# Row statistics moved to ScalarE, a stack read brought forward, and weight splitting moved to later turns and halved, in a one-core attention and mixture-of-experts kernel

## The chip, the cores and the metric

The kernel runs on one core of a Trainium2 chip. Its time is the device time of one execution in microseconds (us). The core has TensorE (PE in the profile, with its weight loads as PEld), VectorE (DVE), ScalarE (ACT), GpSimd (POOL) and SyncE (SP), which run their own instruction streams and meet at semaphores. Transfers issued by SP and by POOL are carried out by the core's 16 DMA engines.

## The reference, cut to what matters

```python
# x: (8, 256, 512), ctx: (8, 256, 128); 32 query heads, 8 key/value heads of width 16
def layernorm(x): return (x - mean(x)) / sqrt(var(x) + 1e-5)
q = layernorm(x); k = v = ctx
scores = einsum('bkgsd,bktd->bkgst', q, k) / 4
x = x + einsum('bkgst,bktd->bkgsd', softmax(scores), v)
h = layernorm(x)
# 8 experts, the best 2 per token, hidden 352; a shared expert, hidden 704
routed = sum over the 2 best e of comb[e] * ((silu(h @ w_gate[e]) * (h @ w_up[e])) @ w_down[e])
shared = (silu(h @ sw_gate) * (h @ sw_up)) @ sw_down
x = x + routed + shared
```

All tensors are float32. The 2048 tokens are 16 tiles of 128 rows, two tiles a batch.

## The kernel before, in words

The kernel has three blocks: attention (`attention`, up to about 305 us), a feed-forward block that does the shared expert for tiles 0 to 7 and all routed tiles (up to about 688 us), and a second feed-forward block for tiles 8 to 15. Engines start a new block together.

**Attention.** Queries and keys are held as three bfloat16 terms each, so that their product keeps float32 accuracy. They are written to memory (`q_scr`, `k_scr`) and read back in another layout as a stack (`read_stack`: `q_stack`, 768 KB, and `k_stack`, 192 KB, in two halves of heads a batch). Scores are computed twice: once to find each row's maximum (`score_for_max`, L882; L929 for batch 0), reduced by VectorE (L609; L614 for batch 0), and once transposed, with the maximum as two more rows of the stack, for the exponentials (`score`, L895), which ScalarE computes (L533). `weigh` (L908) multiplies them with the values. The maxima are split in two bfloat16 terms (`split_max`, L626 and L628), turned by PE (L855), copied (L639) and sent by SP into the stack (`send_max`, L323).

The work runs in eight turns, one a batch, of 16 slots each. Turn n computes the exponential scores of batch n, the maxima of batch n + 1 and, in chosen slots (`JOBS`), prepares the queries and keys of batch n + 2: `query_0` in slot 1, `query_1` in slot 3, `key` in slot 4. The order on every engine is the order of its program; nothing is planned at run time. PE's order in a slot is `score`, half of `score_for_max`, `weigh`, the other half, and the job.

**Ahead of turn 0.** Batches 0 and 1 are prepared, the statistics of tiles 0 to 7 are computed, and batch 0's maxima are found. SP's order is: write batch 0, read its stack, write batch 1, send batch 0's first maxima (`send_max(0, 0, 0)`), read both halves of batch 1's stack. VectorE, after the last maxima of batch 0, runs `split_max(0, 0, 1)` and then `bn_stats` of tiles 8 to 15 (L706); the aggregation (L715) and the steps of the inverse square root (`late_step`) follow, spread over turn 0 from slot 4 on. POOL needs them in turn 1 (`late_rstd`, `normalize`).

**Shared weights.** Each weight is used as a high float32r part and a low part. `Splitter` loads a piece twice (`load_high`, L1048, 704 KB a piece for gate and up, 512 and 192 KB for down; `load_stage`, L1051) and POOL subtracts (`subtract`, L1056). The shared expert has eight pieces, held in order; the stage has two places, so loading piece k + 2 follows the subtraction of piece k. Before the change POOL loads and subtracts pieces 0 and 1 ahead of turn 0, after waiting for batch 1's parts (`parts_written`), and loads 2 and 3; it does 2 and 3 in turn 5, 4 and 5 in turn 6, and 6 and 7 in turn 7. The stage is used again by the router in turn 7 (`router_copy`, slot 13), which waits for all eight. The second block splits the eight experts' weights with the same `Splitter`: expert 0 while PE starts on the shared expert, the rest as buffers come free.

**SP's order in turn n**: second maxima of batch n, context of batch n + 2 (L339), queries and keys of n + 2 to memory, first half of the stack of n + 2, first maxima of n + 1 (L323), second half of the stack. PE waits for the context in the `key` job (L850, slot 4). **POOL's order in turn n**: split queries (L379) and keys of n + 2, normalize n + 3, values of n + 1 (L408), two `add_out` (L418, L420) of batch n - 1, shared weights, two `add_out` of batch n.

Of the kernel before, what the change touches and what calls it, by code (L numbers as in the profile page):

```python
# [9 lines left out]
F32 = mybir.dt.float32  # L10
# [4 lines left out]
ALU = mybir.AluOpType  # L15
# [4 lines left out]
B, S, E = 8, 256, 512  # L20
# [82 lines left out]
SPLIT_TURNS = (5, 6, 7)  # L103
# [17 lines left out]
)  # L121
FIRST_JOBS = (("key", 0), ("query_0", 0), ("query_1", 0), ("query_0", 1), ("query_1", 1), ("key", 1))
# [29 lines left out]
def attention(nc, x_res, ident, ident_bf, ln2, x, ctx512, q_scr, k_scr, xg, sh, sl, shared_src, gate_w, exps, zero, cleared):  # L152
# [8 lines left out]
    with ExitStack() as ctx:  # L161
# [84 lines left out]
        first_scored, first_taken = sem("first_scored"), sem("first_taken")  # L246
        max_split = sem("max_split")
# [31 lines left out]
        def _(sp):  # L279
# [46 lines left out]
            for b in range(2):  # L326
                write_parts(b, b)
                if b == 1:
                    send_max(0, 0, 0)
                for half in range(2):  # L330
                    read_stack(b, b, half)

# [25 lines left out]
        def _(pool):  # L358
# [71 lines left out]
            def shared_weights(n):  # L430

                first = 2 * SPLIT_TURNS.index(n) + 2 if n else 0
                for k in (first, first + 1):
                    splitter.subtract(k, pieces[k], sh[:, k // PIECES], sl[:, k // PIECES])
                    if k + 2 < SETS * PIECES:
                        splitter.load_high(k + 2, pieces[k + 2], sh[:, (k + 2) // PIECES])
                        splitter.load_stage(k + 2, pieces[k + 2])
# [8 lines left out]
            pool.wait_ge(parts_written, 96 * 2)  # L446
            for k in range(2):
                splitter.load_high(k, pieces[k], sh[:, 0])
                splitter.load_stage(k, pieces[k])
            shared_weights(0)  # L450

            def turn(b, n):
                if n + 2 < B:
                    split_queries(b + 2, n + 2, 0)
                    split_queries(b + 2, n + 2, 1)
                    split_keys(b + 2, n + 2)
                if n + 3 < B:
                    for st in range(ST):
                        normalize(b + 3, n + 3, st)
                if n + 1 < B:  # L460
                    values(b + 1, n + 1)
                if n == B - 1:

                    shared_weights(n)
                if n >= 1:
                    for st in range(ST):
                        add_out(b - 1, n - 1, 1, st)
                if n in SPLIT_TURNS[:-1]:
                    shared_weights(n)
                for st in range(ST):  # L470
                    add_out(b, n, 0, st)
            each_batch(pool, turn)
# [4 lines left out]
        def _(act):  # L477
# [22 lines left out]

            def job(slot, b, n):
# [7 lines left out]

            for name, b in FIRST_JOBS:  # L510
                if name == "key":
                    key_high(b, b)
                else:
                    query_high(b, b, int(name[-1]))

# [36 lines left out]
        def _(dve):  # L552
# [145 lines left out]
            def late_step(i):  # L698

                late = slice(4 * ST, NT)  # L700
# [3 lines left out]

            for t in range(4 * ST, NT):
                nc.vector.bn_stats(stats[:, t], x_res[:, t]).then_inc(ln_step, 1)  # L706
                done[0] += 1

            def late_statistics(slot):

                i = slot - (2 * KV - RSQRT_STEPS)
                if i == 0:
                    dve.wait_ge(ln_step, done[0])
                    for t in range(4 * ST, NT):
                        nc.vector.bn_aggr(mean_var[:, t], stats[:, t]).then_inc(ln_step, 1)  # L715
                        done[0] += 1
# [313 lines left out]
class Splitter:  # L1030
# [22 lines left out]
    def subtract(self, k, piece, high, low):  # L1053
        self.pool.wait_ge(self.high_loaded[k % PIECES], 16 * (k // PIECES) + 16)
        self.pool.wait_ge(self.stage_loaded[k % 2], 16 * (k // 2) + 16)
        self.nc.gpsimd.tensor_tensor(self.part(low, piece), self.staged(k, piece), self.part(high, piece).bitcast(F32),  # L1056
                                     ALU.subtract).then_inc(self.split, 1)
# [694 lines left out]
```

## Time and profile before

| | |
|---|---|
| three runs | 803.09, 803.21, 806.18 us (median 803.21) |
| profiled execution | 806.61 us, span 804.9 us from first to last instruction |
| PE busy | 731.8 us (91%) |
| DVE busy | 463.2 us (58%) |
| ACT busy | 282.9 us (35%) |
| POOL busy | 337.3 us (42%) |
| mean granted TensorE clock | 0.984 |

A row of the timeline has the start in us from the span's start, the duration, the engine, the line, the operation, what it writes and reads, its shape, how many instructions were merged, and in brackets the idle time before it with what ended it. "issue" there means that the profile shows nothing waited for. Where the profile says that a transfer took a time to land, that is from its issue to its arrival.

### The profile page before, as it was taken

Reading aid. Unit: us, or ns where it says so; the run is one execution under the profiler, and the core shown is the slowest. Engines: PE = TensorE matmul, PEld = TensorE weight load, DVE = VectorE, ACT = ScalarE, POOL = GpSimd, SP = SyncE. Lnnn points to the kernel's source line nnn. Section 1 sums busy time; section 2 is a strip of 40 time slices with the busy share of each in tenths; the row PEclk is TensorE's granted clock in tenths of the full one; section 3 lists DMA queues with packets and bytes.
Section 4 is the critical chain, followed back from the end, with each engine's and each line's share of the span. In section 5 each row is a group of like instructions: output and inputs, shape, how many; then the busy total and the mean of one; then the engine's idle time right before and its main releaser. Section 6 shows DMA issues by size and latency. Waiting matters only on the chain. (4 is left out here: it accounts for less than half of the span.)

```text
span 804.9 us, 17661 instructions
## 1 busy us (share of the span) xinstructions
PE 731.8 (91%) x5932; PEld 578.4 (72%) x5933; DVE 463.2 (58%) x931; ACT 282.9 (35%) x430; POOL 337.3 (42%) x355
## 2 busy tenths in 40 slices
PE   1569999999999977899999999999999999799996
PEld 1224555555555446799999999999999998699995
DVE  6998888888889863743433333333333333255554
ACT  1015777777766742122212222222222221111120
POOL 3355356546546424523672266357072500222221
PEclk9999999999999988999999999999999999899999
DMA  8894474565595965621444567768386421234333
GB/s 307 209 297 128 103 194 138 138 147 147 155 244 169 261 171 180 215 79 81 165 159 136 154 219 222 235 205 260 112 243 197 154 78 40 79 99 127 120 124 105
DMA packets 115484, 132.75 MB, mean 165 GB/s; under 512 B 6032, under 2 KB 88464, under 8 KB 115440
## 3 DMA queue, kind: packets, MB, share of 16 engines
q1 hardware_dynamic: 90000, 72.12, 31.4%
q0 software_dynamic: 25440, 60.04, 24.5%
q8 instruction: 28, 0.46, 0.2%
q14 instruction: 16, 0.13, 0.1%
HBM read 82.85 MB, written 49.02 MB: 164 GB/s over the span
## 5 line engine op out<-in xcount | busy, mean ns | idle before, releaser
L609 DVE TENSOR_REDUCE maxes<-ps_max 128x2 f32<-128x512 f32 x224 | 148.1, 683 | 18.5 <-PE ps_max L882 16.4
L533 ACT ACTIVATE probs<-ps_score 128x1024 f32<-128x1024 f32 x128 | 131.0, 1025 | 69.5 <-PE ps_score L895 68.8
L1459 DVE TENSOR_TENSOR hiddena<-ps_ua,gateda 128x352 f32<-128x352 f32 x55 | 28.8, 524 | 174.4 <-ACT gateda L1416 174.4
L882 PE MATMUL ps_max<-k_stack,q_stack 96*32 96x256 bf16 (+1 forms) x1096 | 90.5, 277 | 7.6 <-DVE maxes L609 4.1
L882 PEld LDWEIGHTS ps_max<-k_stack,q_stack 96*32 96x32 bf16 (+1 forms) x1096 | 41.9, 97 | 71.5 <-DVE maxes L609 30.4
L1056 POOL TENSOR_TENSOR w_lowa<-stagea,w_higha 128x1408 fp32r<-128x1408 f32 (+2 forms) x32 | 81.4, 2544 | 25.0 <-DMA w_higha<-in_L_ffn_w_gate_dram 23.3
L1416 ACT ACTIVATE gateda<-ps_ga 128x352 f32<-128x352 f32 x55 | 25.6, 465 | 182.6 <-PE ps_ua L1592 182.6
L908 PE MATMUL ps_out<-probs,v_aug 128*32 128x256 f32 x1024 | 81.1, 388 | 7.5 <-ACT out_t L526 7.4
L895 PE MATMUL ps_score<-q_stack,k_stack 98*32 98x512 bf16 (+1 forms) x616 | 79.8, 387 | 2.2 <-DVE maxes L614 1.4
L1420 ACT ACTIVATE h_higha<-ps_ha 128x384 fp32r<-128x384 f32 x55 | 27.1, 492 | 105.2 <-PE ps_ha L1601 105.2
L1392 POOL DMA_INDIRECT y_inb<-y_sorted,slots x32 | 30.4, 949 | 74.9 <-DVE resultb L1497 69.4
L1592 PE MATMUL ps_ga<-w_higha,x_higha 128*128 x156 | 53.7, 344 | 0.0
L1610 PE MATMUL ps_ya<-w_higha,h_higha 128*128 (+1 forms) x117 | 49.7, 424 | 1.6 <-DVE h_lowa L1463 1.4
L1592 PE MATMUL ps_ua<-w_higha,x_higha 128*128 x156 | 50.3, 323 | 0.0
L1592 PE MATMUL ps_ga<-w_higha,x_lowa 128*128 x156 | 50.3, 322 | 0.0
L1592 PE MATMUL ps_ua<-w_higha,x_lowa 128*128 x156 | 50.3, 322 | 0.0
L1592 PE MATMUL ps_ga<-w_lowa,x_higha 128*128 x156 | 50.2, 322 | 0.0
L1592 PE MATMUL ps_ua<-w_lowa,x_higha 128*128 x156 | 50.0, 321 | 0.0
L1547 DVE COPY to_sorta<-ps_ya 128x512 f32<-128x512 f32 x39 | 27.0, 692 | 34.3 <-PE ps_ya L1610 34.3
L418 POOL TENSOR_TENSOR out_raw<-out_raw,rden 128x256 f32<-128x256 f32 x32 | 20.2, 632 | 63.0 <-DVE rden L645 62.9
L1610 PE MATMUL ps_ya<-w_higha,h_lowa 128*128 (+1 forms) x117 | 46.1, 394 | 0.0
L1610 PE MATMUL ps_ya<-w_lowa,h_higha 128*128 (+1 forms) x117 | 46.0, 393 | 0.0
(225 smaller groups left out, 1712.5 us busy)
## 6 DMA issues: line engine op xcount, KB each, us to landing
q_stack<-q_scr SPq DMA_DIRECT2D x16, 768.0 KB, 6.1
x_sorted<-zero SPq DMA_DIRECT2D x8, 1280.0 KB, 11.8
x_ina<-x_sorted SPq DMA_DIRECT2D x39, 256.0 KB, 3.0
y_sorted<-to_sorta SPq DMA_DIRECT2D x39, 256.0 KB, 2.4
q_scr<-q_part SPq DMA_DIRECT2D x8, 768.0 KB, 3.6
stagea<-in_L_ffn_w_gate_dram POOLq DMA_DIRECT2D x8, 704.0 KB, 4.8
stagea<-in_L_ffn_w_up_dram POOLq DMA_DIRECT2D x8, 704.0 KB, 5.5
w_higha<-in_L_ffn_w_gate_dram POOLq DMA_DIRECT2D x8, 704.0 KB, 5.8
```

The source lines that it names most:

```text
L533: nc.scalar.activation(probs[:, k % 2, tc], ps_score[:, tc], ACT.Exp, scale=SCALE).then_inc(exp_done, 1)
L609: nc.vector.tensor_reduce(maxes[:, k // HALF, st, h:h + 2], ps_max[:, pair], AX_X, ALU.max).then_inc(max_taken, 1)
L882: last = nc.tensor.matmul(ps_max[strip, pair, j], q_stack[0:ROWS, n % 2, G * k + 2 * pair + j, st * P + strip.start:st * P + strip.stop], ...
L895: last = nc.tensor.matmul(ps_score[strip, tc, 2 * pair:2 * pair + 2, :], k_stack[:, n % 2, k, tc * P + strip.start:tc * P + strip.stop], q ...
L908: last = nc.tensor.matmul(ps_out[32 * j:32 * j + 32, k % 2, :], v_aug[:, n % 2, tc, k, :], probs[:, k % 2, tc, j, :], start=(tc == 0), sto ...
L1056: self.nc.gpsimd.tensor_tensor(self.part(low, piece), self.staged(k, piece), self.part(high, piece).bitcast(F32), ALU.subtract).then_inc(s ...
L1392: pool.indirect_dma_start(out=y_in[:, par, j], out_offset=None, in_=y[:, :], in_offset=bass.IndirectOffsetOnAxis(ap=slots[:, j, t:t + 1], ...
L1420: nc.scalar.activation(h_high[:], ps_h[:], ACT.Copy).then_inc(h_high_ready, 1)
L1459: nc.vector.tensor_tensor(hidden[:, 0:HID], ps_u[:, 0:HID], gated[:], ALU.mult).then_inc(hidden_ready, 1)
L1547: nc.vector.tensor_copy(y_out[:, ni % 2], ps_y[:]).then_inc(y_read, 1)
L1592: last = nc.tensor.matmul(bank[:, 0:HID], x_part[:, c], w_part(P, cols), start=(c == 0 and k == 0), stop=(c == EC - 1 and k == 2))
L1610: last = nc.tensor.matmul(ps_y[:], h_part[0:rows, c], w_part(rows, cols), start=(first and c == 0 and k == 0), stop=(final and c == HC - 1 ...
```

## The change

ScalarE computes the mean and the sum of squared deviations of tiles 8 to 15 ahead of turn 0, with accumulating `Copy` and `Square` activations into the otherwise idle `out_t`; one VectorE instruction in slot 4 of turn 0 divides the sums, in place of eight `bn_stats` and eight `bn_aggr`. SP reads the first half of batch 1's stack before it sends batch 0's first maxima. POOL does no shared weights ahead of turn 0: pieces 0 and 1 are loaded at the start of turn 5 and subtracted where 2 and 3 were, and 2 and 3 are subtracted at the end of turn 5. Every subtraction with more than one chunk is two instructions; this holds for the experts' weights too.

```diff
-SPLIT_TURNS = (5, 6, 7)
+SPLIT_TURNS = {5: (0, 1, 2, 3), 6: (4, 5), 7: (6, 7)}
+LATE_TILE = 8
...
             for b in range(2):
                 write_parts(b, b)
-                if b == 1:
-                    send_max(0, 0, 0)
                 for half in range(2):
                     read_stack(b, b, half)
+                    if b == 1 and half == 0:
+                        send_max(0, 0, 0)
...
-            def shared_weights(n):
-                first = 2 * SPLIT_TURNS.index(n) + 2 if n else 0
-                for k in (first, first + 1):
+            def shared_weights(some):
+                for k in some:
...
-            pool.wait_ge(parts_written, 96 * 2)
-            for k in range(2):
-                splitter.load_high(k, pieces[k], sh[:, 0])
-                splitter.load_stage(k, pieces[k])
-            shared_weights(0)
             def turn(b, n):
+                if n == min(SPLIT_TURNS):
+                    for k in range(2):
+                        splitter.load_high(k, pieces[k], sh[:, 0])
+                        splitter.load_stage(k, pieces[k])
...
-                if n in SPLIT_TURNS[:-1]:
-                    shared_weights(n)
+                if n in SPLIT_TURNS and n < B - 1:
+                    shared_weights(SPLIT_TURNS[n][:2])
                 for st in range(ST):
                     add_out(b, n, 0, st)
+                if n == min(SPLIT_TURNS):
+                    shared_weights(SPLIT_TURNS[n][2:])
...
+            def deviation(t, spare):
+                act.wait_ge(late_mean, t - LATE_TILE + 1)
+                nc.scalar.activation(spare, x_res[:, t], ACT.Square, bias=mean_var[:, t, 0:1], scale=-1.0,
+                                     accum_out=mean_var[:, t, 1:2]).then_inc(late_var, 1)
+            act.wait_ge(x_rest, 16 * (B - 2))
+            spare = out_t[:].rearrange("p a k s -> p (a k s)")
+            for i, t in enumerate(range(LATE_TILE, NT)):
+                nc.scalar.activation(spare[:, i % 2 * E:(i % 2 + 1) * E], x_res[:, t], ACT.Copy, scale=1.0 / E,
+                                     accum_out=mean_var[:, t, 0:1]).then_inc(late_mean, 1)
+                if i >= 1:
+                    deviation(t - 1, spare[:, (2 + i % 2) * E:(3 + i % 2) * E])
+            deviation(NT - 1, spare[:, 2 * E:3 * E])
...
-            for t in range(4 * ST, NT):
-                nc.vector.bn_stats(stats[:, t], x_res[:, t]).then_inc(ln_step, 1)
-                done[0] += 1
...
-                    dve.wait_ge(ln_step, done[0])
-                    for t in range(4 * ST, NT):
-                        nc.vector.bn_aggr(mean_var[:, t], stats[:, t]).then_inc(ln_step, 1)
-                        done[0] += 1
+                    dve.wait_ge(late_var, NT - LATE_TILE)
+                    nc.vector.tensor_scalar(mean_var[:, LATE_TILE:NT, 1], mean_var[:, LATE_TILE:NT, 1], 1.0 / E, None, ALU.mult).then_inc(ln_step, 1)
+                    done[0] += 1
...
     def subtract(self, k, piece, high, low):
-        self.nc.gpsimd.tensor_tensor(self.part(low, piece), self.staged(k, piece), self.part(high, piece).bitcast(F32),
-                                     ALU.subtract).then_inc(self.split, 1)
+        chunks = piece[2]
+        for some in (slice(0, chunks // 2), slice(chunks // 2, chunks)) if chunks > 1 else (slice(0, 1),):
+            last = self.nc.gpsimd.tensor_tensor(self.part(low, piece)[:, some], self.staged(k, piece)[:, some],
+                                                self.part(high, piece)[:, some].bitcast(F32), ALU.subtract)
+        last.then_inc(self.split, 1)
```

## Rows read from the trace of the kernel before

**Rows 1.** The page: busy time, share of the span, instructions, by engine.
```profile
PE 731.8 (91%) x5932; PEld 578.4 (72%) x5933; DVE 463.2 (58%) x931; ACT 282.9 (35%) x430; POOL 337.3 (42%) x355
```
**Rows 2.** Timeline of PE, from the first scores of turn 0.
```profile
50.15 1.04 PE L895 MATMUL ps_score<-q_stack,k_stack 98*32 98x512 bf16 x8 [1.36 <-DVE maxes L614]
54.60 1.16 PE L882 MATMUL ps_max<-k_stack,q_stack 96*32 96x256 bf16 x10 [3.41 <-DMA k_stack<-k_scr]
...
56.02 1.03 PE L895 MATMUL ps_score<-q_stack,k_stack 98*128 98x512 bf16 x2
59.08 1.21 PE L882 MATMUL ps_max<-k_stack,q_stack 96*128 96x256 bf16 x4 [2.03 <-DVE maxes L609]
...
60.94 1.06 PE L895 MATMUL ps_score<-q_stack,k_stack 98*128 98x512 bf16 x2
...
66.20 0.60 PE L895 MATMUL ps_score<-q_stack,k_stack 98*128 98x512 bf16 x2
...
68.05 0.60 PE L895 MATMUL ps_score<-q_stack,k_stack 98*128 98x512 bf16 x2
```
**Rows 3.** Timeline of DVE, around the start of turn 0 and in its slots 4 and 6.
```profile
50.08 3.37 DVE L626 TENSOR_SCALAR max_part<-maxes 128x32 bf16<-128x32 f32 x1
...
53.60 4.84 DVE L706 BATCH_NORM_STATS2 stats<-x_res 128x6 f32<-128x512 f32 x8
...
69.17 0.63 DVE L715 BATCH_NORM_AGGREGATE mean_var<-stats 128x2 f32<-128x6 f32 x8
...
72.55 1.00 DVE L76 TENSOR_SCALAR rstd<-var 128x8 int32<-128x8 int32 x1
```
**Rows 4.** Timeline of POOL, ahead of turn 0.
```profile
38.34 0.97 POOL L1048 DMA_DIRECT2D shared_high<-in_L_ffn_sw_gate_dram  x1 [6.26 <-DMA k_scr<-k_part]
...
50.21 3.20 POOL L1056 TENSOR_TENSOR shared_low<-sh_stage,shared_high 128x1408 fp32r<-128x1408 f32 x1
```
**Rows 5.** The page's DMA issues: KB each, median us to landing.
```profile
q_stack<-q_scr SPq DMA_DIRECT2D x16, 768.0 KB, 6.1
```
**Rows 6.** Timeline of ACT: its first exponential, and a table load.
```profile
51.24 1.02 ACT L533 ACTIVATE probs<-ps_score 128x1024 f32<-128x1024 f32 x1 [28.57 <-PE ps_score L895]
...
307.85 1.28 ACT L1416 ACT_TABLE_LOAD   x1
315.31 0.46 ACT L1416 ACTIVATE gateda<-ps_ga 128x352 f32<-128x352 f32 x1 [6.18 <-PE ps_ua L1592]
```
**Rows 7.** DMA queues from 44 to 48 us: packets, MB, share of 16 engines.
```profile
q0 software_dynamic: 738, 1.51, 124.7%
q1 hardware_dynamic: 15, 0.01, 0.7%
```
**Rows 8.** Timeline of SP's queue in turn 5.
```profile
205.33 0.40 SPq L339 DMA_DIRECT2D ctx_cur<-in_ctx_dram  x1
...
223.89 0.64 SPq L323 DMA_DIRECT2D q_stack<-max_rows  x1
```
**Rows 9.** Timeline of PE: the key job of turn 5, turn 6's first scores.
```profile
211.01 0.44 PE L850 MATMUL ps_job<-ident,ctx_cur 128*128 128x128 f32 x2
...
230.90 0.61 PE L895 MATMUL ps_score<-q_stack,k_stack 98*32 98x512 bf16 x8 [0.71 <-DMA q_stack<-max_rows]
```
**Rows 10.** Timeline of POOL in turns 5 and 6.
```profile
207.05 1.04 POOL L379 TENSOR_TENSOR q_part<-q_rest,zero 128x512 bf16<-128x512 f32 x1 [4.21 <-DVE q_rest L595]
...
221.13 2.41 POOL L1056 TENSOR_TENSOR shared_low<-sh_stage,shared_high 128x1024 fp32r<-128x1024 f32 x1
...
245.96 0.62 POOL L418 TENSOR_TENSOR out_raw<-out_raw,rden 128x256 f32<-128x256 f32 x1 [10.99 <-DVE rden L645]
```
**Rows 11.** Timeline of DVE in the second block, where the token counts are prepared.
```profile
325.54 3.29 DVE L1171 TENSOR_TENSOR w_lowa<-w_lowa 128x128 f32<-128x128 f32 x2
328.87 2.01 DVE L1173 TENSOR_TENSOR maska<-w_lowa 128x128 bf16<-128x128 f32 x1
```
**Rows 12.** Timeline of PE there: the matmul that counts tokens.
```profile
330.93 0.23 PE L1128 MATMUL ps_counta<-maska,beforea 128*128 128x128 bf16 x1 [1.92 <-DVE maska L1173]
```

More of the change, by code:

```diff
@@ L246, in attention @@
         first_scored, first_taken = sem("first_scored"), sem("first_taken")
+        late_mean, late_var = sem("late_mean"), sem("late_var")
         max_split = sem("max_split")
@@ L462, in turn @@
                 if n == B - 1:
-                    shared_weights(n)
+                    shared_weights(SPLIT_TURNS[n])
                 if n >= 1:
@@ L467, in turn @@
                         add_out(b - 1, n - 1, 1, st)
-                if n in SPLIT_TURNS[:-1]:
-                    shared_weights(n)
+                if n in SPLIT_TURNS and n < B - 1:
+                    shared_weights(SPLIT_TURNS[n][:2])
                 for st in range(ST):
                     add_out(b, n, 0, st)
+                if n == min(SPLIT_TURNS):
+                    shared_weights(SPLIT_TURNS[n][2:])
             each_batch(pool, turn)
@@ L698, in late_step @@
             def late_step(i):
-                late = slice(4 * ST, NT)
+                late = slice(LATE_TILE, NT)
                 dve.wait_ge(ln_step, done[0])
                 return rsqrt_step(nc.vector, i - 1, rstd[:, late], mean_var[:, late, 1], var[:, late], newton[:, late])
-            for t in range(4 * ST, NT):
-                nc.vector.bn_stats(stats[:, t], x_res[:, t]).then_inc(ln_step, 1)
-                done[0] += 1
             def late_statistics(slot):
```

## The prediction

> **What bounds the kernel now.** First the page's busy shares [rows 1]: PE works 91% of the span, every other engine at most 58%. So only what makes PE idle, or run at a low clock, costs time. Next the list of waits for PE, and the timeline where it has long ones. In attention's turns PE's waits are below 1 us each, except at the start of turn 0. There PE does batch 0's first scores at 50.15 us, waits 3.41 us for batch 1's stack, does a little, and waits 2.03 us for VectorE's first maximum [rows 2]. VectorE is late because an instruction on 32 columns, L626, took 3.37 us, eight `bn_stats` of 4.84 us stand behind it, and only then comes the first L609 [rows 3]. From 59.08 on PE runs on, and everything up to the end follows it; a gain there is carried to the end if no later wait takes it back.
>
> **Batch 1's stack.** SP issued its first read behind the maxima, at 44 us, while POOL's weight loads, begun at 38.34 [rows 4], filled the engines: between 44 and 48 us their queue moved 1.51 MB, SP's 0.01 MB [rows 7]. After the change nothing stands before the read but the wait for batch 1's parts, which ended at 38.34 [rows 4] (the same semaphore released POOL), and no weights are in flight. With the usual 6.1 us [rows 5] the queries' half lands near 44.5 and the keys' a little later, at least 4 us before it is needed. The maxima, now behind this read, get there by about 46 and are needed at 50.15. Both are covered. If they weren't, PE would wait for the rest as it did before, at most 3.41 us.
>
> **VectorE ahead of turn 0.** L626 ran beside POOL's subtraction (50.21, 3.20 us) [rows 3, 4] and ended with it. Without the subtraction it costs what its kind costs elsewhere, 0.2 us. The maxima are split at about 50.5, and with the eight `bn_stats` gone VectorE is free from then.
>
> By the Trainium skill (SBUF — State Buffer, Who interferes with whom), VectorE's two-port operations and GpSimd take one shared port pair in turns, each for a whole instruction. Here the trace agrees: 3.37 us for a 0.2 us operation, ending with POOL's.
>
> **The sum at the start.** A score group's row of 1.04 us overlaps what follows by some 0.17 us, as rows at the low clock do, so the first maxima scores start at 50.15 + 0.87 = 51.0 instead of 54.60 [rows 2]. From there to the next score takes as before 56.02 - 54.60 = 1.42 us, to 52.4, and one score group later, at 53.3, PE is at the point that it reached at 59.08. VectorE must have finished one L609 by then: it starts when its scores are there, at 51.6, and takes 0.69. So PE doesn't wait, and the gain is 59.08 - 53.3 = **5.8 us**. If only the stack's wait went and VectorE's stayed as it is it would be nothing, if the reverse, 2.2 us at most; both go.
>
> **The clock.** PE's rows are long until about 64.9, 5.8 us after 59.08: the same two matmuls take 1.06 us at 60.94 and 0.60 at 66.20 [rows 2]; that is the 1.2 GHz level and then the 2.4 GHz level. After the change PE has no gap from 50.15 on; if it again gets the high level 5.8 us after its last gap, that is at 56.0, while the old course moved by 5.8 us has it at 59.1. Slots 2 and 3 took (66.20 - 60.94) / 2 = 2.63 us each, slot 4 took 1.85 [rows 2], so 3.1 us of such work shrink by 30%: **0.9 us**, of which VectorE's 1.9 us in a slot with a query job leaves some 0.8. Bounds: 0 (the level comes as late as before) and 1.6 (both slots at once).
>
> **ScalarE.** It was idle for 28.57 us until 51.24 [rows 6]. Its 16 new instructions read 512 columns. None like it is in the trace; the nearest rows are 0.46 us (352 columns) and 1.02 (1024 columns) [rows 6], so 7 to 16 us from 22.7 on, done by 39. Cost 0; without that cover it would be the whole.
>
> A rule that speaks against it, in the Trainium skill (ScalarE: Activation LUTs, What ACT_TABLE_LOAD costs): a function outside the loaded set costs a table load, 2.66 us a switch. `Square` and `Exp` could be in two sets. The row shows that a load is done ahead of the instruction's wait: at 307.85, the activation itself at 315.31 [rows 6]. So by row or rule two loads would lie in the idle time too, and the sum stays.
>
> **Slot 4 of turn 0.** Eight `bn_aggr` of 0.63 us together go [rows 3]; the one division comes. Alone it costs 0.2; if POOL is splitting queries at that moment it is held as L76 was, 1.00 us [rows 3]. PE waits for VectorE in these slots, so this is -0.5 to +0.4; I take 0.
>
> **POOL in turn 5.** Four loads are issued before the first query is split. POOL was idle 4.21 us there [rows 10]; four issues at 0.8 us are 3.2, so POOL isn't late. The subtractions of pieces 0 and 1 (2 x 3.2 us and their loads' issue, 9.5 us from 221.13) end at 230.7; two `add_out` follow to 233.4; pieces 2 and 3 take 7.4 us, to 240.8; then the values of batch 7, not needed before turn 7. The next that matters, `add_out` at 245.96, had 10.99 us of idle time before it [rows 10]. Cost 0. Pieces 4 to 7 keep their place.
>
> **Transfers in turn 5.** Here something is lost. The context for the key job was issued at 205.33 and PE used it at 211.01 without waiting [rows 8, 9]; a stack read of 6.1 us [rows 5], issued at 201, is in front of it and keeps the engines until 207.5. Now POOL issues four loads of 0.72 MB from 202.9 (207.05 less its 4.21 us of idle time [rows 10]) to 206. Rows 7 say that what was issued first goes first. With two of them before the context, at 1.51 MB in 4 us, it lands near 207.5 + 3.8 = 211.3; with three, 213.2; with all four, 215.1. PE would stand 0.3, 2.2 or 4.1 us. POOL issues one each 0.8 us, so by 205.33 it has issued two and is at the third: I take **+1.5** (0 to +4.1). Everything on PE is behind this wait. On the other side PE's wait of 0.71 at 230.90 for the first maxima goes [rows 9]: they were issued at 223.89 [rows 8], just after POOL's load; now that load comes 0.9 us later, as piece 0 takes 3.3 us to subtract instead of 2.41 [rows 10]. **-0.7** (0 at worst).
>
> The Trainium skill (DMA: Bandwidth & Descriptors, Queues, rings and completion order) says that a DMA engine goes round the queue rows that have work, packet by packet. By that the small context would not stand behind the weights, and the +1.5 would be 0. Rows 7, 15 packets against 738, speak for the order of issue.
>
> **Halved subtractions.** In the second block VectorE's two L1171 and its L1173, 0.3 us each where POOL is quiet, took 3.29 and 2.01 us beside POOL's splitting of expert 0, and PE waited 1.92 us for the last [rows 11, 12]. Halves let VectorE in earlier once, but it then meets the second half and the short piece, which isn't halved and starts later. -1.9 to +0.5; I take 0. POOL's extra instructions for the experts, 24 by about 0.1 us, lie in its long waits for PE.
>
> **Sum**: -5.8 - 0.8 + 0 + 1.5 - 0.7 + 0 = **-5.8 us**. The profiled execution took 806.61 (span 804.9); it would become 800.8. The runs without profile have a median of 803.21, 3.4 less, and two of three lie within 0.1 of it: I predict **797.4 us**.
>
> **Rivals.**
> 1. The context waits behind all four loads: 4.1 instead of 1.5, and the 0.71 stays. 797.4 + 2.6 + 0.7 = 800.7. For it: rows 7, 8. Against: only two loads were issued before it. 0.13.
> 2. The packets of both queues alternate (the page's rule named above gives this): nothing lost, 797.4 - 1.5 = 795.9. For it: there are stretches where both queues move data. Against: rows 7. 0.13.
> 3. Turn 0 takes the gain back: VectorE limits slots 4 to 8, PE waits 0.2 to 0.75 us a slot there, and half of the gain is spent: 800.3. Against: these waits are tied to VectorE's own order, which moves along with PE. 0.08.
> 4. The clock stays at 1.2 GHz through turn 0, as it did ahead of turn 0, where PE also had little pause: 16 slots by 2.63 - 1.77 = 0.86 us are 13.8, less 5.8: 803.2 + 8.0 = 811.2. It decides from the seventh slot on, when the gain is used up. Against: the course before rose after 5.8 us without a gap, and there are fewer gaps now. 0.05.
> 5. The change doesn't do what it says (its sums take 2.1 us each, end at 56 and hold the first exponential by 5 us): 797.4 + 4.9 = 802.3. 0.03.
>
> The forecast has 0.58; its own range is 795 to 799. Half a per cent, 4.0 us, is what a measurement here can tell from no change. Faster by over that (below 799.2): the forecast, rival 2 and a little of 1, 0.74; within: the rest of 1, 3 and 5, 0.20; slower: 0.06. Range for 8 in 10, from the best ends of the clock and of the halves (795.9 - 0.8 - 1.9 = 793.2) to rival 1 and 3 with a little room: 793.2 to 801.5.
>
> **What would show it.** Right: L626 at about 50 us takes 0.2; the first L882 begins at 51 with no DMA before it; the next L609 pair by 52; PE's score rows fall to 0.60 by 56; ACT ends its 16 instructions before 40; a DMA wait of 1 to 2 us before L850 in turn 5, at about 204; none for maxima at turn 6. Wrong: another wait of over 1 us between 50 and 60, rows of 1.0 us after 60, a POOL wait in front of PE in turns 5 to 7, or a longer second block.

## The result, and the profile after

Over 15 runs each, the kernel before has a median of 803.09 us (800.66 to 807.47) and the changed one 800.27 us (798.79 to 801.93): ratio 0.9967, 95% interval 0.9952 to 0.9981. The change gains 2.8 us (by the interval 1.5 to 3.9), where 5.8 were forecast (797.4). The time lies in the range; the size of the gain was missed by half.

The profiled execution after took 799.37 us (span 797.5), 7.2 less than the profiled one before. That difference is not the change's: the profiled execution before was 3.5 us above its median, this one 0.9 below. So the comparison below goes by where TensorE (PE) stands against before at the same piece of work, and it ends with attention. There the shift is -3.06 us, which agrees with the medians; what the two traces differ by behind it (4 us more) is not in the medians. The halved subtractions didn't make it either: e4 below, without them, has the same 4 us.

The page's busy times after; PE has 3.0 us less, ACT 10.5 us more with 32 more instructions [rows 1]:
```profile
PE 728.8 (91%) x5932; PEld 576.4 (72%) x5933; DVE 456.0 (57%) x916; ACT 293.4 (37%) x462; POOL 341.4 (43%) x385
```

Code lines have moved: the scores are L908 (L895 before), scores for maxima L895 (L882), the reduction of maxima L627 (L609), the split of maxima L644 (L626), the key job L863 (L850), POOL's subtraction L1071 (L1056). The timeline of PE after, at the start of turn 0, answers to [rows 2]:
```profile
50.10 1.04 PE L908 MATMUL ps_score<-q_stack,k_stack 98*32 98x512 bf16 x8 [1.31 <-DVE maxes L632]
50.93 1.18 PE L895 MATMUL ps_max<-k_stack,q_stack 96*32 96x256 bf16 x10
...
52.37 1.03 PE L908 MATMUL ps_score<-q_stack,k_stack 98*128 98x512 bf16 x2
53.20 1.06 PE L895 MATMUL ps_max<-k_stack,q_stack 96*128 96x256 bf16 x4
...
57.39 0.60 PE L908 MATMUL ps_score<-q_stack,k_stack 98*32 98x512 bf16 x8
```
Both waits are gone: L895 starts at 50.93 instead of 54.60, and PE is at 53.20 where it was at 59.08, a shift of -5.9 us. The long rows end by 57.2. VectorE after answers to [rows 3]:
```profile
50.08 0.18 DVE L644 TENSOR_SCALAR max_part<-maxes 128x32 bf16<-128x32 f32 x1
...
51.62 1.29 DVE L627 TENSOR_REDUCE maxes<-ps_max 128x2 f32<-128x512 f32 x2 [1.13 <-PE ps_max L895]
...
62.22 0.94 DVE L728 TENSOR_SCALAR mean_var<-mean_var 128x8 f32<-128x8 f32 x1
```
The split takes 0.18 us and VectorE now waits for PE. ACT's first new pair, the end of its last, and its first exponential [rows 6]:
```profile
22.56 0.63 ACT L528 ACTIVATE out_t<-x_res 128x512 f32<-128x512 f32 x1
23.08 0.20 ACT L528 ACTIVATION_READ_ACCUMULATOR out_t<-x_res 128x1 f32 x1
...
33.00 0.19 ACT L508 ACTIVATION_READ_ACCUMULATOR out_t<-x_res,mean_var 128x1 f32 x1
51.20 1.02 ACT L551 ACTIVATE probs<-ps_score 128x1024 f32<-128x1024 f32 x1 [18.01 <-PE ps_score L908]
```
All is over by 33.2 us, with 18 us to spare.

With the faster clock the shift grows to -6.98 us and stays there for four turns. Then PE, in turn 5, answers to [rows 9]:
```profile
202.01 0.60 PE L859 MATMUL ps_job<-ident,xn 128*128 128x128 f32 x4
...
207.10 0.45 PE L863 MATMUL ps_job<-ident,ctx_cur 128*128 128x128 f32 x2 [2.95 <-DMA ctx_cur<-in_ctx_dram]
207.35 1.06 PE L908 MATMUL ps_score<-q_stack,k_stack 98*128 98x512 bf16 x2
```
and POOL and SP's queue, which issue the transfers, answer to [rows 8, 10]:
```profile
195.85 0.99 POOL L1061 DMA_DIRECT2D shared_high<-in_L_ffn_sw_gate_dram  x1
196.85 0.81 POOL L1064 DMA_DIRECT2D sh_stage<-in_L_ffn_sw_gate_dram  x1
197.63 0.78 POOL L1061 DMA_DIRECT2D shared_high<-in_L_ffn_sw_up_dram  x1
198.37 0.79 POOL L1064 DMA_DIRECT2D sh_stage<-in_L_ffn_sw_up_dram  x1
198.35 0.42 SPq L343 DMA_DIRECT2D ctx_cur<-in_ctx_dram  x1
```
Windows of the same stretch (busy time by engine, then the granted clock, the DMA share and GB/s) show the price that came behind the wait:
```profile
207.00:209.00 2.00, 1.90 (x10) 0.91 (x14) 0.55 (x2) 0.94 (x2) 0.48 (x1) 0.58 1.02 374
209.00:211.00 2.00, 2.00 (x32) 1.01 (x28) 1.25 (x2) 1.07 (x2) 1.51 (x4) 0.56 1.07 389
211.00:213.00 2.00, 2.00 (x28) 1.12 (x18) 1.39 (x3) 1.53 (x3) 0.00 (x0) 1.00 1.06 331
```
PE waits 2.95 us for the context, issued 7.0 us earlier than before but landing 8.6 us after its issue instead of 3.1, and afterwards it runs at the 1.2 GHz level until 211. The key job stands at -3.91, the next output job at -2.55 (211.82 against 214.37): 4.4 us of 7.0 are given back. At turn 6 the 0.71 us wait [rows 9] is gone and some 0.5 us come back: -3.11.

How the four loads and the context shared the engines is in the DMA queues, between 200 and 202 us and between 204 and 206 us (packets, MB, share of 16 engines; q0 is POOL's, q1 SP's):
```profile
q0 software_dynamic: 440, 0.68, 152.3%
q1 hardware_dynamic: 11, 0.01, 1.4%
...
q0 software_dynamic: 421, 0.62, 102.8%
q1 hardware_dynamic: 178, 0.08, 22.5%
```
At first the weights move nearly alone; from about 203 us both queues move data. The first two loads had landed by 206.2 us, the context landed at 206.95, and the other two loads at 208.2 and 210.2, though the third was issued 0.7 us before the context.

### The profile page after: what moved, and what is told of

Read it like the earlier page. It is cut to its first block and busy times, and to the rows that moved or that the text cites. A ratio compares the mean times of both kernels' runs of the same rounds, so it can differ in the third digit from the quotient of the medians.

```text
span 797.5 us, 17708 instructions
## 1 busy us (share of the span) xinstructions
PE 728.8 (91%) x5932; PEld 576.4 (72%) x5933; DVE 456.0 (57%) x916; ACT 293.4 (37%) x462; POOL 341.4 (43%) x385
## 5 line engine op out<-in xcount | busy, mean ns | idle before, releaser
L627 DVE TENSOR_REDUCE maxes<-ps_max 128x2 f32<-128x512 f32 x224 | 148.2, 683 | 20.3 <-PE ps_max L895 18.4
L1071 POOL TENSOR_TENSOR w_lowa<-stagea,w_higha 128x704 fp32r<-128x704 f32 (+2 forms) x56 | 84.7, 1532 | 23.9 <-DMA w_higha<-in_L_ffn_w_gate_dram 23.4
L895 PE MATMUL ps_max<-k_stack,q_stack 96*32 96x256 bf16 (+1 forms) x1096 | 90.4, 276 | 2.4 <-DVE maxes L627 2.3
L895 PEld LDWEIGHTS ps_max<-k_stack,q_stack 96*32 96x32 bf16 (+1 forms) x1096 | 42.5, 98 | 65.5 <-DVE maxes L627 27.1
L908 PE MATMUL ps_score<-q_stack,k_stack 98*32 98x512 bf16 (+1 forms) x616 | 80.2, 387 | 1.4 <-DVE maxes L632 1.3
L921 PEld LDWEIGHTS ps_out<-probs,v_aug 128*32 128x32 f32 x1024 | 25.0, 109 | 27.9 <-issue 16.7
```

The source lines that it names most:

```text
L627: nc.vector.tensor_reduce(maxes[:, k // HALF, st, h:h + 2], ps_max[:, pair], AX_X, ALU.max).then_inc(max_taken, 1)
L895: last = nc.tensor.matmul(ps_max[strip, pair, j], q_stack[0:ROWS, n % 2, G * k + 2 * pair + j, st * P + strip.start:st * P + strip.stop], ...
L908: last = nc.tensor.matmul(ps_score[strip, tc, 2 * pair:2 * pair + 2, :], k_stack[:, n % 2, k, tc * P + strip.start:tc * P + strip.stop], q ...
L921: last = nc.tensor.matmul(ps_out[32 * j:32 * j + 32, k % 2, :], v_aug[:, n % 2, tc, k, :], probs[:, k % 2, tc, j, :], start=(tc == 0), sto ...
L1071: last = self.nc.gpsimd.tensor_tensor(self.part(low, piece)[:, some], self.staged(k, piece)[:, some], self.part(high, piece)[:, some].bitc ...
```

## Experiments

Each was timed on a chip beside the kernel before (medians of before: 802.57, 802.93 and 802.78 us in three groups of four, in the order e1 to e4; e5, e7, e10 and e11; e6 and e12 to e14). "Shift" is where PE stands against before's trace, at slot 8 of turn 0 (76.20 us before), at turn 5's first output job (214.37) and at attention's last job (287.75).

| run | median us | ratio, 95% interval | shift turn 0 | turn 5 | end |
|---|---|---|---|---|---|
| the change | 800.27 | 0.9967 (0.9952 to 0.9981) | -6.95 | -2.55 | -3.06 |
| e1 late loads | 803.03 | 1.0002 (0.998 to 1.0023) | -6.42 | -6.43 | +1.98 |
| e2 one piece early | 799.06 (one run) | | -6.60 | -2.77 | -3.24 |
| e3 weights as before | 798.01 | 0.9951 (0.9929 to 0.9973) | -5.02 | -5.03 | -5.05 |
| e4 no halves | 800.75 | 0.9976 (0.9961 to 0.9991) | -6.44 | -1.53 | -2.18 |
| e5 statistics alone | 799.41 | 0.9958 (0.9934 to 0.9982) | -3.37 | -3.39 | -1.95 |
| e6 stack alone | 801.53 | 0.9988 (0.997 to 1.0007) | -0.63 | -0.64 | +0.11 |
| e7 weights alone | 802.78 | 0.9998 (0.9979 to 1.0017) | -3.84 | +0.82 | +0.16 |
| e10 loads after first query | 803.73 | 1.001 (0.9993 to 1.0027) | -6.89 | -6.89 | +0.61 |
| e11 e3 with halves | 798.78 | 0.9947 (0.9927 to 0.9966) | -4.06 | -4.08 | -4.41 |
| e12 loads ahead of turn 0 | 794.93 | 0.9912 (0.9894 to 0.993) | -7.64 | -6.26 | -6.74 |
| e13 e12 without halves | 796.36 | 0.9915 (0.9895 to 0.9936) | -7.38 | -6.07 | -4.94 |
| e14 subtract in turn 0 | 803.21 | 1.0011 (0.9994 to 1.0028) | -6.70 | +0.45 | +0.72 |

**Who is in front of the context.** The first two kernels move the loads behind it, wholly or in half.

```diff
 # e1: in POOL's turn
-                if n == min(SPLIT_TURNS):
-                    for k in range(2):
-                        splitter.load_high(k, pieces[k], sh[:, 0])
-                        splitter.load_stage(k, pieces[k])
...
                 if n + 1 < B:
                     values(b + 1, n + 1)
+                if n == min(SPLIT_TURNS):
+                    for k in (0, 1):
+                        splitter.load_high(k, pieces[k], sh[:, 0])
+                        splitter.load_stage(k, pieces[k])
```


> The changed kernel with one edit: in turn 5 the loads of pieces 0 and 1 are issued after the values of batch 6 (some 12 us later) instead of ahead of the first query's split. Theory A (the four loads stand before the context in the DMA engines' order): the wait of 2.95 us before the key job of turn 5 goes, PE's rows after it stay at 0.60 us, so that the 1.36 us lost in slots 5 and 6 come back too; PE's shift against the kernel before stays at 7.0 us to the end of turn 5 and grows to 7.5 at turn 6 as the maxima arrive in time; median 800.3 - 4.3 = 796.0 us. Rival B (the context is late for another reason, as the stack's read before it): the wait stays near 3 us, 800.3. Rival C (the loads then delay something later, the stack's first half for batch 7 or the maxima of batch 6): the key job's wait goes and a wait of 1 to 4 us for a DMA appears at the start of turn 6, 797 to 800.

The context's wait went as expected (key job at 204.58), but theory A's 796 fell: the time was that of before, 803.03. What was seen is rival C's wait, at a higher price than its 800. PE in the timeline of e1:
```profile
228.51 0.71 PE L908 MATMUL ps_score<-q_stack,k_stack 98*32 98x512 bf16 x8 [3.96 <-DMA q_stack<-max_rows]
```
and POOL:
```profile
208.87 0.99 POOL L1061 DMA_DIRECT2D shared_high<-in_L_ffn_sw_gate_dram  x1
...
219.92 3.34 POOL L1071 TENSOR_TENSOR shared_low<-sh_stage,shared_high 128x704 fp32r<-128x704 f32 x2 [5.00 <-DMA sh_stage<-in_L_ffn_sw_gate_dram]
```
The loads now went ahead of the keys' writes, SP's stack read could be issued only at 221.25, and the maxima, behind it in SP's order, at 222.74. The wait of 3.96 us is only part of the price: between 229 and 235 us the granted clock was 0.50, and another 2.8 us went there; a second stretch at about that clock, from 263 to 266 us, lies where 1.5 us more were lost (+0.46 to +1.98).

```diff
 # e2: at the start of turn 5
-                    for k in range(2):
+                    for k in (0,):
 # and behind the values of batch n + 1
+                if n == min(SPLIT_TURNS):
+                    for k in (1,):
+                        splitter.load_high(k, pieces[k], sh[:, 0])
+                        splitter.load_stage(k, pieces[k])
```


> The changed kernel with only piece 0 (two loads, 1.44 MB) issued at the start of turn 5, piece 1 after the values. Theory A: the context lands 1.44 MB at some 0.35 MB/us = 4 us sooner than 8.6 us after its issue, so PE does not wait or waits under 0.5 us. Rival B (late for another reason): still near 3 us. If the engines shared themselves out evenly, the wait would be about half, 1.5 us.

The timeline of PE in e2:
```profile
206.88 0.41 PE L867 MATMUL ps_job<-ident,ctx_cur 128*128 128x128 f32 x2 [2.35 <-DMA ctx_cur<-in_ctx_dram]
```
With only two loads ahead (issued at 196.22 and 197.22) the wait is still 2.35 us of 2.95. Theory A's number, below 0.5, fell with it. Where the bytes went is in the DMA queues of e2, between 202 and 204 us and between 204 and 206 us (packets, MB, share of 16 engines; q0 is POOL's, q1 SP's):
```profile
q0 software_dynamic: 289, 0.74, 116.2%
q1 hardware_dynamic: 49, 0.03, 4.7%
...
q0 software_dynamic: 65, 0.18, 27.2%
q1 hardware_dynamic: 256, 0.12, 25.8%
```
Most of the context (0.13 MB) moves only behind the last of the weights. The two loads were moved between about 200 and about 205 us, as they shared the engines with the end of the stack read, and the context's own time came on top.

**The parts.**

```diff
 # e3: the change without its new weight order and halves
-SPLIT_TURNS = {5: (0, 1, 2, 3), 6: (4, 5), 7: (6, 7)}
+SPLIT_TURNS = {5: (2, 3), 6: (4, 5), 7: (6, 7)}
...
+            pool.wait_ge(parts_written, 96 * 2)
+            for k in range(2):
+                splitter.load_high(k, pieces[k], sh[:, 0])
+                splitter.load_stage(k, pieces[k])
+            shared_weights((0, 1))
...
-                if n == min(SPLIT_TURNS):
-                    shared_weights(SPLIT_TURNS[n][2:])
 # also without the loads at the start of turn 5, and with whole subtractions as in e4
```


> The kernel before with the statistics on ScalarE and the new order of the stack, but the shared weights loaded and split as before and in whole subtractions. No wait for the context in turn 5. At the start of turn 0 VectorE's L626 kind is held by POOL's subtraction for 3.4 us again, so the second maxima are split at 53.7 and the first L609 kind begins at 53.8: PE is about 1.5 us later than in the changed kernel at slot 1, a gain of 4 to 4.5 us there against the kernel before, with the clock 5 in all, and nothing lost in turn 5. Theory A: median 803.1 - 5 = 798 us, better than the whole change. If the moved weights were worth their price, it would be above 800.3.

Met: 798.01. Its timelines of DVE, PE and POOL:
```profile
50.08 2.15 DVE L643 TENSOR_SCALAR max_part<-maxes 128x32 bf16<-128x32 f32 x1
...
52.59 0.37 PE L867 MATMUL ps_job<-ident_bf,max_part 128*32 128x128 bf16 x2 [0.48 <-DVE max_part L645]
...
48.99 3.19 POOL L1068 TENSOR_TENSOR shared_low<-sh_stage,shared_high 128x1408 fp32r<-128x1408 f32 x1 [7.33 <-DMA sh_stage<-in_L_ffn_sw_gate_dram]
```
The split is held until POOL's subtraction ends (52.2), but that costs PE only 0.48 us there. Another 0.79 us goes before turn 0's key job (62.76): VectorE waits there for the query split of POOL, which is still busy with the shared weights until 59.6. The start is worth 5.0 us without touching the weights; moving the weights adds 1.9 at the start and takes 4.4 in turn 5.

```diff
 # e5: the kernel before, with deviation() and the accumulating activations added, and
-            for t in range(4 * ST, NT):
-                nc.vector.bn_stats(stats[:, t], x_res[:, t]).then_inc(ln_step, 1)
...
+                    dve.wait_ge(late_var, NT - LATE_TILE)
```


> Only the statistics of tiles 8 to 15 are moved to ScalarE. Theory: the stack still lands at 54.6 us, VectorE is free at 53.7 instead of 58.3 us, so PE's second wait (2.03 us) goes and its first (3.41) stays: shift -2 to -2.5 us from 59 on, all of it kept to the end, median 800.5 to 801. Rival (the instruction on 32 columns, held by POOL, is what counts): VectorE late all the same, shift under 1 us, 802.5.

799.41: the second wait went and the first stayed (3.14 us), which gives about the expected shift, -2.54 at 59.08. The clock rose earlier too, which the expectation left out: -3.36 at 66.2. PE also lost 1.58 us at 239.69 in this execution with nothing that the profile shows waited for, so its end shift is 1.4 us less than the median says.

```diff
 # e6: the kernel before, with
-                if b == 1:
-                    send_max(0, 0, 0)
                 for half in range(2):
                     read_stack(b, b, half)
+                    if b == 1 and half == 0:
+                        send_max(0, 0, 0)
```


> Only batch 1's first stack read is put ahead of batch 0's maxima. Theory: the first scores for maxima start at 51.0 instead of 54.6 us, but VectorE is held until 58.35 us by the instruction on 32 columns and the eight statistics, so PE only waits there instead: shift 0 to -0.3 us, 802.7 to 803.1. Rival (the later POOL loads make its subtraction later and the hold shorter): up to 1.5 us gained.

-0.63 us at the start, twice what was expected: the rival is right in part, as POOL's subtraction began at 49.43 and VectorE's split was held 2.56 us instead of 3.37. It is gone again at turn 6, where PE waited 1.43 us for the maxima instead of 0.71. The median, 801.53, is 1.2 us under that of before, but the interval of the ratio includes no change. In the timeline of PE in e6 the wait has changed its name:
```profile
50.97 1.20 PE L882 MATMUL ps_max<-k_stack,q_stack 96*32 96x256 bf16 x10
...
58.27 1.21 PE L882 MATMUL ps_max<-k_stack,q_stack 96*128 96x256 bf16 x4 [3.92 <-DVE maxes L609]
```
The two serial waits before (3.41 for the stack, 2.03 for VectorE) are one wait for whichever is later. 3.37 and 0.63 alone make 4.0; together, in e3, 5.0.

```diff
 # e7: the kernel before, with the change's POOL loads and order, subtractions whole
-SPLIT_TURNS = (5, 6, 7)
+SPLIT_TURNS = {5: (0, 1, 2, 3), 6: (4, 5), 7: (6, 7)}
```


> Only the weights are moved (no halves, statistics by VectorE, maxima ahead of batch 1's stack as before). Theory: at the start the stack lands in time, as no weights are in flight, and VectorE's split takes 0.2 us instead of 3.37, but its eight statistics of 4.84 us stay before the first maximum, so PE reaches at about 56 us what it reached at 59.1: gain 3.1 us. In turn 5 the context wait takes 3 us, with a stretch at 1.2 GHz behind it 4.3, and the 0.7 us wait at turn 6 goes. In all +0.5: median 803 to 804. Rival (the loss in turn 5 goes with the earlier start alone): gain of 1 to 3 us, 800 to 802.

802.78, 0.2 us under the range expected. At the start the shift is -3.18 at 59.08 (3.1 expected) and, with the clock, -3.84. PE waits 3.15 us for the context, and the whole gain at the start is used up there: -3.84, then +0.82. So the loss is no result of the earlier start; it comes from the loads' place.

**Halves.**

```diff
 # e4: the change, with
-        for some in (slice(0, chunks // 2), slice(chunks // 2, chunks)) if chunks > 1 else (slice(0, 1),):
...
+        self.nc.gpsimd.tensor_tensor(self.part(low, piece), self.staged(k, piece), self.part(high, piece).bitcast(F32),
+                                     ALU.subtract).then_inc(self.split, 1)
```


> The changed kernel with whole subtractions again. If halving does nothing, 800.3 us and PE's wait at the token count in the second block is the same as in the changed kernel (0.5 us) apart from the phase of the clock. If it is what shortened that wait from 1.92 us, the wait is near 2 us again and the median 1 to 1.5 us higher, 801.5. Turn 5 as in the changed kernel: about 3 us before the key job.

800.75 against 800.27, intervals overlapping. Its trace shows no wait for the token count at all, so the shorter wait in the second block after the change (0.5 us) was not the halves' doing. There is none in e3, e5, e7 and e13 either, all with whole subtractions; it is 1.1 us in e6, whole too, and 0.4 to 1.4 us in the kernels with halves.

The next kernel, e11, is e3 with that edit turned round: the halves of the change are kept.

> Statistics by ScalarE and the early stack, weights where they were before, but the subtractions in halves. In the run without halves VectorE's split of the maxima was held 2.15 us by POOL's subtraction at 50 us and PE waited 0.48 us and 0.6 us around it. Theory: halves let VectorE in at the first one's end, at most 1.6 us held, PE gains 0 to 0.5 us: median 797.5 to 798. Rival: halves gain nothing, as VectorE meets the second half as well: 798.0 or 0.3 more.

The timeline of DVE in e11:
```profile
50.11 0.54 DVE L643 TENSOR_SCALAR max_part<-maxes 128x32 bf16<-128x32 f32 x1
50.69 1.62 DVE L645 SCALAR_TENSOR_TENSOR max_part<-maxes,max_part 128x32 bf16<-128x32 f32 x1
```
VectorE gets in between the halves (POOL's row is 48.95 to 52.26) and then stands behind the second: 2.16 us held in all against 2.15. 798.78 against 798.01, in two groups; by the ratios, 0.9947 against 0.9951, they are equal: the rival, nothing gained, is what was seen. The shift at slot 8 is 1 us smaller than in e3 for another reason, PE's row at turn 0's key job:
```profile
63.10 0.69 PE L862 MATMUL ps_job<-ident,ctx_cur 128*128 128x128 f32 x2 [2.45 <-DVE q_rest L612]
```
PE came there earlier, at the high clock, but POOL came to the query split at 59.97 (59.61 in e3), so PE gained nothing and fell back to the low level behind the wait.

**Another place in the turn.**

```diff
 # e10: in POOL's turn 5, and no longer at its start
                     split_queries(b + 2, n + 2, 0)
+                    if n == min(SPLIT_TURNS):
+                        for k in range(2):
+                            splitter.load_high(k, pieces[k], sh[:, 0])
+                            splitter.load_stage(k, pieces[k])
                     split_queries(b + 2, n + 2, 1)
```


> The whole change, but in turn 5 POOL issues the loads of pieces 0 and 1 after it has split the first 128 queries of batch 7, not before. That is some 4 us later, behind the issue of the context. Theory (the weights' bytes issued ahead of the context make PE's wait): no wait for the context before the key job of turn 5, shift against before stays near -7 us through turn 5. The 2.8 MB then stand before the writes of the queries, which are done by about 211.5 us; SP's stack read needs them only at about 216, so nothing late comes of it (in the run with late loads it was 221 and cost all). Median 796, ratio 0.991. Rival (the place does not matter, there is always something of SP behind 2.9 MB of weights): the wait moves to the stack or to the maxima of turn 6, median 799 to 803.

The theory's figure fell; the rival's wait came, at 0.7 us over its range: 803.73. The context was in time (-6.89 at the output job), but the writes of the keys were slow behind the weights, the stack read was issued at 219.85 (theory: needed at 216), and SP's maxima behind it at 221.95. PE in the timeline of e10:
```profile
228.79 1.04 PE L908 MATMUL ps_score<-q_stack,k_stack 98*32 98x512 bf16 x8 [5.50 <-DMA q_stack<-max_rows]
```
My reason that the writes would be done by 211.5 left out that they share the engines with the weights: between 206 and 218 us the DMA was full, over 300 GB/s in each window of 2 us. Behind the 5.50 us wait the granted clock was 0.50 until 234, and another 2.7 us went (-2.11 to +0.56).

**Bytes or subtractions.**

```diff
 # e12: ahead of turn 0; nothing at the start of turn 5
+            pool.wait_ge(parts_written, 96 * 2)
+            for k in range(2):
+                splitter.load_high(k, pieces[k], sh[:, 0])
+                splitter.load_stage(k, pieces[k])
```


> The whole change, but the loads of pieces 0 and 1 are issued where they were before the change (ahead of turn 0, from 38.3 us), while their subtractions stay in turn 5. This parts the two things that the move did: no subtraction beside VectorE at 50 us, and no 2.9 MB in turn 5 ahead of SP's transfers. Theory (the bytes in turn 5 take the gain back, wherever in the turn they are issued): start as in the whole change (shift -7 us), no wait for the context nor for the maxima of turn 6, shift -7 to the end of attention, median 795.8 to 796.5, the best so far. Rival (POOL's subtractions of four pieces in turns 5 and 6 are late, or the loads of pieces 2 to 5 behind them collide with turn 6's stack): shift of -3 to -5 at the end of attention, 798 to 800.

794.93 us, 0.9 under the range expected, ratio 0.9912 (0.9894 to 0.993): 7 to 8 us under before, and its interval lies wholly under the change's. The key job in the timeline of PE in e12:
```profile
204.75 0.44 PE L863 MATMUL ps_job<-ident,ctx_cur 128*128 128x128 f32 x2
```
and windows of turn 5 of e12, with the columns as above:
```profile
202.00:204.00 2.00, 2.00 (x29) 1.12 (x22) 1.56 (x3) 1.61 (x3) 1.07 (x1) 1.00 0.00 0
204.00:206.00 2.00, 2.00 (x20) 0.91 (x24) 2.00 (x4) 1.61 (x3) 1.15 (x2) 1.00 0.00 0
```
No wait, and the DMA engines are idle where the change moves 350 GB/s. PE's first rows are those of the change to 54.1 us. The loads fill the engines from 40 to 52 us (238 to 370 GB/s in windows of 2 us), but batch 1's first stack read, issued ahead of them at 38.09 and 38.47, lands 5.9 and 6.4 us later, as in the change (5.9 and 6.3). So once the stack goes first the loads don't hurt ahead of turn 0; the subtractions do, and only those needed to move.

The next kernel, e13, is e12 with the edit of e4.

> As the run with the loads ahead of turn 0, without the halved subtractions. Two pairs so far (the whole change with and without halves 800.3 and 800.75; weights in their old place with and without 798.8 and 798.0) show no effect of the halves. Theory: within 0.5 us of the run with halves. Rival: halves let VectorE in earlier in the second block, 1 to 2 us slower without them.

796.36: 1.4 us more in the medians, with intervals that overlap almost wholly (0.9894 to 0.993 and 0.9895 to 0.9936). The medians of the three pairs differ by -0.5, +0.8 and -1.4 us with halves, the ratios by -0.7, -0.3 and -0.2 us; none is clear of the noise. One place in the traces does differ: the wait for the first maxima of turn 6 is 0.70 to 1.43 us in before, e3, e5, e6 and e13, with whole subtractions, and 0.29, none and 0.22 us in e11, e12 and e14, with halves. In the change and in e4 and e7, where the maxima are issued some 5 us ahead of POOL's next load, there is none either way. So a gain of up to about 1 us from halves stays open.

```diff
 # e14: e12, with
-SPLIT_TURNS = {5: (0, 1, 2, 3), 6: (4, 5), 7: (6, 7)}
+SPLIT_TURNS = {0: (0, 1), 5: (2, 3), 6: (4, 5), 7: (6, 7)}
...
-                if n == min(SPLIT_TURNS):
-                    shared_weights(SPLIT_TURNS[n][2:])
```


> The whole change with the loads of pieces 0 and 1 ahead of turn 0 and their subtractions at the end of POOL's turn 0 (from about 75 us), so that pieces 2 and 3 are loaded there too and turn 5 has what it had before the change. Theory: start gain kept (-7), turn 5 as before, with the wait of 0.7 us at turn 6: 796 to 796.8. Rival (any weight load in any turn meets SP's context or stack): a new wait of 2 to 4 us for a transfer in turn 1, 798 to 800.

803.21; neither figure was reached, since what came was not a transfer. The timelines of DVE, POOL and PE in e14:
```profile
74.14 3.95 DVE L83 SCALAR_TENSOR_TENSOR rstd<-newton,rstd 128x8 f32<-128x8 f32 x1
...
74.75 3.31 POOL L1069 TENSOR_TENSOR shared_low<-sh_stage,shared_high 128x704 fp32r<-128x704 f32 x2
...
78.75 0.62 PE L893 MATMUL ps_max<-k_stack,q_stack 96*32 96x256 bf16 x8 [3.59 <-DVE maxes L625]
79.15 1.07 PE L919 MATMUL ps_out<-probs,v_aug 128*32 128x256 f32 x8
```
An operation on 8 columns (0.15 us elsewhere) was held 3.95 us and ended with POOL's second half; PE waited 3.59 us and then ran at the lower level (granted clock 0.50 to 0.52 from 78 to 84 us). With what went behind the wait the shift fell from -6.70 to +0.45, 7 us. By the Trainium skill (SBUF — State Buffer, Who interferes with whom) a VectorE instruction with two SBUF inputs contends with a GpSimd instruction that reads SBUF. This row, 3.95 us for an operation with two such inputs, agrees. The reductions beside POOL's subtractions (L625, 1.27 us for two as ever) are not held. A subtraction belongs where VectorE's small operations are not on PE's path.

## Why the prediction was right or wrong

- **The start: right.** -5.9 us by 53.20 (5.8 forecast); L626's kind 0.18 us (0.2), the first maxima scores at 50.93 (51.0), the reduction pair at 51.62 (51.6). e3, e5 and e6 confirm that both waits had to go together.
- **The clock: near, a little more.** -6.98 less -5.9 is 1.1 us, where 0.8 was taken. The level rose by 57.2, not 56.
- **ScalarE, slot 4, POOL in turn 5: right.** ScalarE ended at 33.2 (39 at most); slot 4's division took 0.94 us, held as L76 was, inside the bounds; PE waited for POOL nowhere in turns 5 to 7.
- **The transfer in turn 5: the step that failed.** The term "+1.5 (0 to +4.1)" measured 2.95 us of wait and 1.36 of clock behind it, 4.4 in all by the shifts. The mechanism, the small context behind weights issued first, was right: the wait is there when the loads stand there (e7, with two of them e2) and gone when they don't (e1, e10, e12). The size was not. Its working went wrong in three places. It let the weights begin at 1.51 MB in 4 us as soon as the stack read ends, while they overlapped its end and took some 5 us for two loads (e2); it gave the context itself no time; and it priced the wait only, though long rows had stood behind the waits at the start of turn 0 too [rows 2]; e2 (2.35 us of wait), e4 (3.45) and e7 (3.15) lost the same 1.36 us between key and output job. "With two, 0.3 us" measured 2.35 in e2.
- **Rival 1** has nearly the measured time (800.7 against 800.27) but by luck, as its reasons weren't met: the 0.71 at turn 6 did go, the third and fourth load landed behind the context, and they add only 0.6 us (2.35 to 2.95). **Rival 2**, alternate packets, falls with the wait: by that rule of the Trainium skill (DMA: Bandwidth & Descriptors, Queues, rings and completion order) nothing would have been lost. Between 200 and 202 us POOL's queue moved 440 packets and SP's 11. But the strict order of issue that the prediction reads from [rows 7] doesn't hold either: between 204 and 206 us it was 421 to 178, and the context overtook the third load. Two loads went first, then both queues moved. Rivals 3, 4 and 5 are excluded by the shift that stays at -6.98 for four turns.
- **Turn 6: the wait went, for another reason.** The 0.71 us are gone and some 0.5 arrived. The prediction had the maxima lead POOL's load by 0.9 us, as the subtraction takes longer. They led by 5.2 (217.02 against 222.24), as SP issued them 6.9 us earlier than before while PE was only 2.6 ahead, and POOL came late to its subtraction (218.57).
- **Halves: 0 was taken**, and no pair shows a difference that is clear of the noise.

With 4.4 instead of 1.5 the sum is -5.8 + 2.9 = -2.9 us; measured were -2.8. The two small misses, 0.3 us more from the clock and 0.2 less at turn 6, nearly cancel.

## What to carry to other kernels

When a load is moved into a steady loop, list what the loop's small transfers have in front of them at that moment: 2.8 MB in turn 5 cost 4 to 8 us at three different places in it, at the wait for the context or at that for the maxima, and nothing ahead of turn 0, where batch 1's stack was issued before them. Move the part that hurts and leave the rest: here the subtraction ran beside VectorE, the load did not, and separating the two gave 794.93 us where moving both gave 800.27. And price a PE pause of some us with the slow clock after it: here 1.4 us behind waits of 2.35 to 3.45 us in turn 5, and 2.7 to 2.8 behind those of 3.96 and 5.50 us at turn 6.

## What was not expected of the hardware

- Each accumulating activation is followed by an instruction of its own, 0.19 to 0.20 us; the pair on 512 columns starts every 0.61 us for `Copy` and 0.71 for `Square`, and no table load shows for either.
- A VectorE operation on 8 columns was held from 74.14, before POOL's subtraction began at 74.75 (POOL was issuing a load until 74.74), through both halves of it. So by the profile it had begun first, and it was still the one that waited.
- From 50.1 us on the change and e12 have the same work and no wait until 63 us, yet PE's first short rows come at 57.17 in the one and at 55.71 in the other. That is 0.7 us at slot 8, and e12 gives more than that back in a stretch of long rows from 69.67 to 72 us (-7.64, later -6.26). e13 has nearly the same course (-7.38, later -6.07). Whether the loads ahead of turn 0, which these two share, have to do with it, or only chance, is open.
